# Summing up to three far products of a tile on GpSimd, and adding one set of columns for them on TensorE

## The edit

GpSimd adds each product after the first of a tile into the first third of `tmp` as soon as it is made, in four pieces. Before, it did so for the third product alone. TensorE then adds one set of columns (three matmuls) per tile, where it added two sets for a tile with two or three products. `FARV`, the count of GpSimd's pieces that other engines wait by, follows.

```diff
-FARV = [sum(len(far_of(u)) + (len(far_of(u)) == 3) for u in range(t)) for t in range(NTL + 1)]
+FARV = [sum(max(0, 2 * len(far_of(u)) - 1) for u in range(t)) for t in range(NTL + 1)]
...
                         pool.tensor_mul(tmp[:, j * VA_W + w0:j * VA_W + w0 + 4 * SLOT],
                                         vaug[:, v0 + w0:v0 + w0 + 4 * SLOT],
                                         view(sct, (t % TPC) * 48 + j * 16 + 4 * g, (1, 4), (0, SLOT))).then_inc(m_fv)
-                if len(offs) == 3:
-                    for g in range(4):
+                    for g in range(4 if j else 0):
                         w0 = g * 4 * SLOT
-                        pool.wait_ge(m_fv, 4 * FARV[t] + 9 + g)
+                        pool.wait_ge(m_fv, 4 * FARV[t] + 8 * j - 3 + g)
                         pool.tensor_add(tmp[:, w0:w0 + 4 * SLOT], tmp[:, w0:w0 + 4 * SLOT],
-                                        tmp[:, 2 * VA_W + w0:2 * VA_W + w0 + 4 * SLOT]).then_inc(m_fv)
+                                        tmp[:, j * VA_W + w0:j * VA_W + w0 + 4 * SLOT]).then_inc(m_fv)
...
             def far_add(t):
-                n = min(2, len(far_of(t)))
-                if not n:
+                if not far_of(t):
                     return
                 pe.wait_ge(m_fv, 4 * FARV[t + 1])
-                for j in range(n):
-                    for b in range(3):
-                        w = min(HPB, H - b * HPB) * SLOT
-                        c0 = j * VA_W + b * HPB * SLOT
-                        m = pe.matmul(po[:, b * 512:b * 512 + w], ident[:, :], tmp[:, c0:c0 + w], start=False,
-                                      stop=(j == n - 1))
+                for b in range(3):
+                    w = min(HPB, H - b * HPB) * SLOT
+                    c0 = b * HPB * SLOT
+                    m = pe.matmul(po[:, b * 512:b * 512 + w], ident[:, :], tmp[:, c0:c0 + w], start=False, stop=True)
                 m.then_inc(m_fa)
```

## The program it belongs to

```python
def fenwick_mask(T):
    m = np.zeros((T, T), dtype=bool)
    for i in range(T):
        ...
        step = 1
        while i - step >= 0:
            m[i, i - step] = True
            step *= 2
    m &= np.tril(np.ones((T, T), dtype=bool))
    ...
qkv = (x @ W_qkv + b_qkv).reshape(B, T, 3, H, Dh)          # x is layer-normed, B=16, T=2048, C=1024
attn = jnp.einsum('bhtd,bhsd->bhts', q, k) * scale
attn = jnp.softmax(jnp.where(mask, attn, -jnp.inf))
out = jnp.einsum('bhts,bhsd->bhtd', attn, v)
return out @ W_proj + b_proj
```

## Baseline

| | |
|---|---|
| median of 3 runs | 734.1 us (733.41 to 734.64) |
| profiled execution, its own time | 738.23 us |
| its span on the slowest core (core 1) | 736.7 us (all cores 726.1 to 736.7) |
| busy TensorE matmul / weight load | 88% / 61% |
| busy VectorE / ScalarE / GpSimd | 69% / 51% / 46% |
| granted TensorE clock, mean per core | 0.957 to 0.97 of full |

### Its profile

One profiled execution on the slowest core, in us unless ns is written; L12 is line 12 of the kernel. 1 busy time (PEld: TensorE's weight loads), 2 busy tenths in 40 slices (PEclk: granted clock), 3 DMA queues, 4 the chain that ended last, 5 costly groups with the idle time before them and its releaser, 6 DMA issues.

```text
span 736.7 us, 17627 instructions; the slowest of 8 cores (726.1 to 736.7 us)
## 1 busy us (share of the span) xinstructions
PE 648.7 (88%) x5628; PEld 447.4 (61%) x5628; DVE 509.3 (69%) x858; ACT 375.8 (51%) x865; POOL 340.2 (46%) x477
## 2 busy tenths in 40 slices
PE   1699679999999999999999999999999999996753
PEld 0584356676757676666757575767676675763421
DVE  4401667776778978888776677677788888776551
ACT  1344235656564655656564656455465656462512
POOL 3000291624255786757580404244265759666500
PEclk9999699999999999999999999999999999996775
DMA  9999341342534242333524343524343352414122
GB/s 180 163 164 166 89 59 30 69 120 44 145 58 144 44 130 60 89 113 45 142 47 144 59 144 59 137 51 114 74 79 110 45 144 58 88 30 87 30 85 71
DMA packets 112471, 68.33 MB, mean 93 GB/s; under 512 B 99775, under 2 KB 99903, under 8 KB 112384
## 3 DMA queue, kind: packets, MB, share of 16 engines
q1 hardware_dynamic: 106656, 58.24, 33.9%
q0 software_dynamic: 5728, 8.98, 8.3%
HBM read 35.29 MB, written 16.78 MB: 71 GB/s over the span
## 4 chain that ended last, share of the span: by engine, by line
PE 53%; DVE 24%; issue 11%; ACT 7%; DMA 3%; DVEq 1%; ACTq 0%; SPq 0%
PE p_job L719 19%; PE p_job L810 11%; PE p_job L735 8%; PE p_sc L750 4%; DVE s_obuf L424 4%; DVE s_bs L368 3%; PE p_o L770 3%; ACT s_pm L591 3%; DVE s_x L433 3%; DVE s_pm L414 2%; DVE s_ebuf L406 2%; DVE s_qZ L393 2%; DVE s_bs L436 2%; DMA s_oT<-s_obuf 2%; PE p_job L828 2%
## 5 line engine op out<-in xcount | busy, mean ns | idle before, releaser
L341 POOL TENSOR_TENSOR s_tmp<-s_vaug,s_sct 128x264 bf16<-128x264 bf16 x272 | 176.7, 683 | 199.8 <-PE p_o L801 199.8
L719 PE MATMUL p_job<-s_xT,s_wqkv 128*128 128x256 bf16 x2048 | 244.0, 274 | 6.8 <-ACT s_qT L564 4.7
L414 DVE TENSOR_TENSOR s_pm<-s_pm,s_mask 128x512 bf16<-128x512 bf16 (+1 forms) x256 | 144.8, 566 | 121.7 <-ACT s_pm L591 119.3
L719 PEld LDWEIGHTS p_job<-s_xT,s_wqkv 128*128 128x128 bf16 x2048 | 195.3, 98 | 34.2 <-issue 11.1
L591 ACT ACTIVATE s_pm<-p_sc 128x512 bf16<-128x512 f32 (+1 forms) x256 | 148.2, 581 | 74.7 <-PE p_o L770 50.8
L328 POOL TENSOR_TENSOR s_x<-s_x,s_bpb 128x256 f32<-128x256 f32 x128 | 102.5, 835 | 157.5 <-DVE s_bpb L518 79.5
L810 PE MATMUL p_job<-s_wproj,s_oT 128*128 128x512 bf16 x512 | 126.0, 391 | 6.3 <-DMA s_oT<-s_obuf 6.3
L735 PE MATMUL p_job<-s_wqkv,s_xT 128*128 128x512 bf16 x512 | 119.7, 379 | 0.0
L770 PE MATMUL p_o<-s_vaug,s_pm 128*128 128x66 bf16 x992 | 73.3, 195 | 33.1 <-DVE s_obuf L424 27.4
L750 PE MATMUL p_sc<-s_qZ,s_kT 128*128 128x256 bf16 x496 | 98.3, 279 | 1.9 <-ACT s_pm L591 1.9
L770 PEld LDWEIGHTS p_o<-s_vaug,s_pm 128*128 128x128 bf16 x992 | 63.0, 99 | 53.9 <-issue 46.4
(11 more groups left out here) (59 smaller groups left out, 486.3 us busy)
## 6 DMA issues: line engine op xcount, KB each, us to landing
s_x<-x SPq DMA_DIRECT2D x32, 512.0 KB, 4.5
y<-s_x SPq DMA_DIRECT2D x32, 512.0 KB, 2.9
s_wqkv<-wqkv POOLq DMA_DIRECT2D x3, 2048.0 KB, 35.4
s_wproj<-wproj POOLq DMA_DIRECT2D x1, 2048.0 KB, 62.9
s_xT<-s_xn SPq DMA_TRANSPOSE x60, 3.1
s_bpb<-bproj SPq DMA_DIRECT2D x1, 512.0 KB, 9.9
s_oT<-s_obuf SPq DMA_TRANSPOSE x32, 3.1
s_win<-win POOLq DMA_DIRECT2D x1, 256.0 KB, 63.2
```

Of the source, the lines that this page charges most:

```text
L341: pool.tensor_mul(tmp[:, j * VA_W + w0:j * VA_W + w0 + 4 * SLOT], vaug[:, v0 + w0:v0 + w0 + 4 * SLOT], view(sct, (t % TPC) * 48 + j * 16 + ...
L414: dve.tensor_tensor(pm[:, p0:p0 + w], pm[:, p0:p0 + w], mask[:, 0:w], OP.min).then_inc(m_mask)
L719: t = pe.matmul(b[:, k * CH:(k + 1) * CH], wqkv[:, w:w + 128], xT[:, x0:x0 + CH], start=(k == 0 and d == 0), stop=(k == 1 and d == NDC - 1))
```

## Forecast, written ahead of the run

TensorE was taken as the largest part of the chain of waits (53%), with VectorE and ScalarE at chunk ends; 734.1 - 6.5 (TensorE) + 3.5 (VectorE) = 731.1 us, range 724.5 to 739.

## On the chip

Change in run time: +2.2%.

The changed kernel takes 752.1 us where the kernel before takes 734.4 us in the same comparison: 1.022 times as long (95% interval 1.0181 to 1.0259). All ratios here leave out executions in which the cores of one die ran at a visibly lower clock; the medians that are given with them can include such executions.

What follows compares the result with a forecast made beforehand.

Steps and rivals of the forecast that it cites:

- With about 60% of it on the path, I count -6.5 us: TensorE, 24 tiles: one set of columns fewer saves about 0.45 us each, 10.8 us; about 60% shortens the run, -6.5 us.
- has room: GpSimd's 96 more additions, about 82 us, fit its 199.8 us wait; sums end near 381, before TensorE adds at 386.25.
- In even tiles the extra 3.4 us fall on a stretch that TensorE sets: Even tile of each chunk: GpSimd's extra additions slow VectorE only where TensorE sets the pace; no cost was counted.
- The cost on VectorE, 3.5 us at the chunks' ends: Odd tiles: later bias additions slow a mask and two padded-query copies, 0.3 us in each of some 12 chunks, +3.5 us.
- The counter-case (742 us): Slower VectorE costs 1 us at 12 chunk ends; TensorE's saving mostly lost in waits, -4 us: 742 us; slower given 0.28.

## Looking back

### Why the prediction was wrong

It forecast 731.1 us from a saving of 6.5 us on TensorE and a cost of 3.5 us on VectorE; the kernel takes 752.1 us, 2.2% more than before.

**The main cause** is GpSimd's extra additions, by two ways. With them alone, TensorE still adding two sets of columns, the kernel took 1.0223 times the time of before: all of the loss.

- *Even tiles.* The additions keep GpSimd reading for 3.5 us longer per tile (14.6 us for 11.1), just where VectorE multiplies q by k for the next far keys and masks. These take 1.18 and 0.80 us there in place of 0.68 and 0.41. VectorE normalises 1.5 us later, and TensorE's wait for it grows from 0.78 to 2.58 us. After the longer wait the granted clock falls in some chunks: eight matmuls of 512 columns took 3.39 us in place of 1.89. This fall is a large part of the price. With the change in the even tiles alone (1.0151 times before), two neighbouring chunks of one core had the same wait of 2.66 us; the one in which the clock then fell lasted 43.40 us, the other 41.74, where a chunk before took 41.16. Six repeated matmuls ahead of the wait made the changed kernel 5.4 us faster.
- *Odd tiles.* ScalarE's exponential for the far keys reuses the memory from which GpSimd multiplied two tiles before, and waits for that tile's count, which now includes the later additions. With the change in the odd tiles alone (1.0140 times before), this wait came to 13.7 us, where the trace of the kernel before lists none, while TensorE's wait for VectorE's normalised output did not grow. ScalarE's next work is hidden activations of the feed-forward part; TensorE waited 11.1 us for them, where it had waited 1.9, and after such a wait, too, eight matmuls took 3.54 us in place of 1.89. With more slots for the exponentials, which left 0.5 us of ScalarE's wait, the changed kernel came back from 752.1 to 747.9 us.

Removing only the reading (fills, which read nothing, in place of the additions, with ScalarE waiting for them) left 1.0212 times before; removing only ScalarE's wait, 1.0185; removing both, 1.0065. The two ways overlap: while both are there, removing one regains little. What the last 0.65% is was not separated; in that run the bias additions still came late. Nor was it run how much of the reading's cost falls to the odd tiles.

Point by point:

- "With about 60% of it on the path, I count -6.5 us": this step failed. The work did go: with TensorE's part alone it was 11.6 us less busy, near the 10.8 us forecast. But the time was 0.9986 times before (0.9965 to 1.0007), about -1 us. TensorE's share of the chain of waits is not the share of a saving that is kept: most of it came back as waiting, 5.2 us more for VectorE's normalised output and 4.9 us more for ScalarE's copies of q.
- GpSimd "has room" for the added sums, since it waited 199.8 us for TensorE and its sums end before TensorE needs them: true of TensorE, and no answer for the others. ScalarE waits on the same counter, for the reuse of its own buffer, and four more sums ahead of that count made a wait where there had been none (13.7 us with the change in the odd tiles alone). The dependency stood in the code and was put at nothing.
- "In even tiles the extra 3.4 us fall on a stretch that TensorE sets": this step failed too. In the chunks with three products VectorE was slowed there and TensorE's wait for it grew, from 0.78 to 2.58 us. The one stretch that the prediction read, 364 to 390 us, shows an odd tile, at the end of a sequence; the next chunk there has no far keys to prepare, and that is the work of VectorE that the additions slowed in the other chunks.
- The cost on VectorE, 3.5 us at the chunks' ends: the mechanism was there, but it was not the whole cost. VectorE became 17.4 us busier; with the change in the odd tiles alone it was 11.2 us busier, and the copies of the padded queries took 612 ns for 523. In the run with both causes removed these copies were slow as well (656 ns), and it lost 0.65%, about 5 us, so the term may have been near its price; it was not measured by itself. The slowing in the even tiles and the fall of TensorE's clock were in no term of the sum.
- The counter-case (742 us) had the slower VectorE and the lost saving, also at the chunk ends. It lay 10 us short; the clock and ScalarE's wait were not in it.

On the contention the Trainium skill, page "SBUF — State Buffer", section "Who interferes with whom", says that a VectorE instruction with two inputs in SBUF contends with a GpSimd instruction that reads SBUF, and not with one that only writes; and that one with at most one SBUF input, outside certain modes, does not contend. The traces agree: a mask took 0.80 us beside additions and 0.42 beside fills, and the residual addition, with one input in PSUM, took 0.68 us beside GpSimd's additions as it does alone. The layer norm, with one large input, was slowed (1.11 us for 0.81); no run here shows whether it ran in one of those modes.

On the clock the traces show the lower of its two levels, 1.2 GHz in place of 2.4, for a stretch soon after TensorE's longer wait (granted clock 0.55 of full from 294.70 to 298.20 us). The page "TensorE: Matmul & The Clock Gate" of the Trainium skill, section "What's actually happening", says that a monitor of the engine's recent activity passes half or all of the clock's pulses; the 3.39 us in place of 1.89 fit that.

### What to carry to other kernels

Idle time of an engine is room only if every reader of its counters, and every engine that its work slows, is asked: look for all waits on the semaphore that moves, buffer reuse included, and for the two-input VectorE work that lies in the stretch of GpSimd's new busy time. Price a saving on the engine with most of the chain by taking it away in one representative chunk and following which wait grows; here about 1 us was kept of 11.6. Where two late arrivals hide one another, undo each alone and both together before naming a cause.

### What the runs showed of the hardware

A TensorE wait that is 1.8 us longer (2.58 for 0.78) cost up to 1.5 us more behind it, in eight matmuls at the lower clock level. Whether the clock fell after such a wait differed from chunk to chunk: after two waits of 2.66 us on one core eight matmuls of one kind took 3.32 us once and 1.89 us once, and the chunks lasted 43.40 and 41.74 us. Two cores of one die with nearly the same wait in all (38.1 and 37.4 us) had spans of 732.8 and 739.8 us, at mean clocks of 0.963 and 0.957. Work without any use, six repeated matmuls just ahead of the wait, shortened the kernel from 752.1 to 746.7 us.
